# Value products between the attention heads, the slot clearing moved, and query and key tails written in pairs

## The chip, the cores and the metric

One core of a Trainium2 chip runs the whole program. The metric is device time in microseconds, the median of three runs.

## The reference

Thirty-two sequences of 165 tokens (36 image patches and a class token, then 128 text tokens) of width 192 go through one layer:

```python
h = concat([patch_embed(x) + pos, txt], axis=1)          # 32 x 165 x 192
q, k, v = split(layernorm(h) @ W_qkv + b_qkv, 3)          # 8 heads of 192 by a plain reshape
a = softmax(q @ k.T) / sqrt(192)
h = h + (a @ v) @ W_proj + b_proj
z = layernorm(h)
p = softmax(z @ gate_w.T)                                  # 8 experts, the best 2 of each token
w = top2(p) / sum(top2(p))                                 # 1650 places in each expert
h = h + sum over the two experts of w * (buf + (silu(g) * u) @ w2[e])   # buf = z in its place
# g, u = halves of (rmsnorm(2 * buf) * norm_w[e]) @ w13[e]
```

## The kernel before

A front stage embeds the image patches, writes the rows of all sequences to DRAM and splits the weights into high and low parts, since every product runs as three to five passes over such parts. Then GpSimd (POOL) issues nine DMAs that clear the expert slots, and fills the padding columns. The second stage takes one sequence in a turn: scores, softmax, transpose and value product of each of its eight heads, then the output projection, then query, key and value products of the next sequence, with the normalisation, routing and scatter of rows into expert slots beside it. Accumulators are five PSUM banks used as a ring, in an order fixed for each kind of turn; ScalarE (ACT) copies each result as the high part and VectorE (DVE) subtracts it for the low part, and a bank comes free when the later of the two is done. The value products of the next sequence go through DRAM (stored by chunks, loaded by heads). A third stage runs the eight experts, and the change leaves it as it is.

Of the kernel before, what the change touches and what calls it, by code (L numbers as in the profile page):

```python
# [34 lines left out]
COUNT_STEP = 8  # L35
XT_STEP = 8
V_CHUNKS = ((0,), (1,), (2, 3))
# [22 lines left out]
class Uses:  # L60
# [5 lines left out]
    def __init__(self, banks):  # L66
        pv = [("pv", g) for g in range(HEADS)]
# [3 lines left out]
        xt, y = [("xt", 0)], [("y", 0), ("y", 1)]  # L71
        turn = xt + [pv[5], v[0], pv[6], v[1], pv[7]] + v[2:4] + y + q + k + [("zt", 0), v[4], v[5], ("log", 0)] + v[6:]
        self.lists = {
            "before": xt + v + q + k,
            "first": pv[:5] + turn,
            "mid": pv[:5] + [("cnt", 0)] + turn,
            "last": pv[:5] + [("cnt", 0)] + pv[5:] + y + [("zt", 0), ("log", 0)],
            "after": [("cnt", 0)],
        }
        self.banks = banks  # L80
        assert len(self.lists["mid"]) % banks == 0
# [16 lines left out]
def build(nc, x, txt, tok_w, tok_b, cls_tok, pos_emb, w_qkv, b_qkv, w_proj, b_proj, gate_w, w13, w2, norm_w, out):  # L98
# [42 lines left out]
    with persistent:  # L141
# [6 lines left out]
        bank = [persistent.enter_context(nc.psum_tensor(f"bank{n}", [128, 512], F32)) for n in range(8)]  # L148
        ring = bank[:GB]
# [170 lines left out]
        q_doubled = sem("q_doubled")  # L320
        o_doubled = [sem(f"o_doubled{t}") for t in range(2)]
# [65 lines left out]

        def runs_of(g):
# [7 lines left out]
            return runs  # L396

# [44 lines left out]
        def _(sp):  # L442
            def load_w(dst, src, third, signal):


                if third == 2:
                    sp.dma_start(dst, src).then_inc(signal, 16)
                    return
                to = dst.rearrange("p (n c) -> p n c", c=2 * D)
                of = src.rearrange("p (n k d) -> p n k d", k=2, d=D)  # L450
                for k in range(2):
                    sp.dma_start(to[:, :, 128 * k:128 * k + 128], of[:, :, k, 0:128]).then_inc(signal, 16)
                    sp.dma_start(to[:, :, 256 + D1 * k:256 + D1 * k + D1], of[:, :, k, 128:D]).then_inc(signal, 16)  # L453


# [15 lines left out]
            def store_images(r):  # L471
                sp.wait_ge(emb_ready, GRID * (r + 1))
                for s in range(SEQS):
                    first = (r * SEQS + s) * S + 1
                    dst = h_rows[first:first + IMG_T - 1, :].rearrange("(h w) d -> h w d", w=GRID)
                    sp.dma_start(dst, emb[s * GRID:(s + 1) * GRID, :, :]).then_inc(emb_stored, 16)
# [5 lines left out]
            for s in range(SEQS):  # L482
                sp.dma_start(pos[s * GRID:(s + 1) * GRID, :], pos_rows).then_inc(image_args_loaded, 16)
# [9 lines left out]
            for n in range(3):  # L493
                rows = W // (2 * D)
                load_w(bias_raw[n * rows:(n + 1) * rows, :], b_qkv[n * W:(n + 1) * W].rearrange("(n c) -> n c", c=2 * D), n, bias_loaded)
            sp.wait_ge(w_low, 1)
            load_third(2)
            sp.wait_ge(token_bias, 2)
            sequences = h_rows[0:N, :].rearrange("(b s) d -> b s d", s=S)
# [15 lines left out]
            sp.dma_start(proj_bias[:], b_proj.rearrange("(a d) -> a d", a=1).to_broadcast([T0, D])).then_inc(const_loaded, 16)  # L515
            with nc.allow_non_contiguous_dma(reason="few small columns"):
                gate_cols = gate_w.rearrange("e d -> d e")
                sp.dma_start(gate_t[:, 0, :], gate_cols[0:128, :]).then_inc(const_loaded, 16)
                sp.dma_start(gate_t[0:D1, 1, :], gate_cols[128:D, :]).then_inc(const_loaded, 16)
                norm_c = norm_w.rearrange("e d -> d e")  # L520
                sp.dma_start(norm_cols[:, 0, :], norm_c[0:128, :]).then_inc(const_loaded, 16)
                sp.dma_start(norm_cols[0:D1, 1, :], norm_c[128:D, :]).then_inc(const_loaded, 16)
                sp.dma_start(norm_cols[D1:2 * D1, 1, :], norm_c[128:D, :]).then_inc(const_loaded, 16)
            store_images(RT - 1)
            sp.wait_ge(emb_stored, 16 * (B + 1))
# [14 lines left out]
            def store_v(b, turn, part, t):  # L540

                for n in range(4 * t, 4 * t + 4):
                    if n == 2 and part != "before":
                        double_o(turn, part, 1)
                    sp.wait_ge(ring_dve, position(part, turn, ("v", n), "d"))
                    sp.dma_start(v_chunk(n), v_out[0:V_TOKENS[t][1], n % V_SLOTS].bitcast(F32)).then_inc(v_stored[n], 16)
# [22 lines left out]

            def turn(i, part, two_follow=True):  # L570
                if part != "first":
                    sp.wait_ge(h_mid_ready, i)
                load_v(i, 1)
# [4 lines left out]
                load_tokens(sp, h_res, i, res_loaded)  # L578
                double_o(i, part, 0)
                if part == "last":  # L580
                    double_o(i, part, 1)
                else:
                    for loaded in v_loaded:
                        sp.wait_ge(loaded, i * 64 + 64)
                    store_v(i + 1, i, part, 0)
                    sp.wait_ge(ring_full, position(part, i, ("pv", HALF - 1)))
                    load_v(i + 1, 0)
                    if two_follow:
                        next_h(i + 2)
                sp.wait_ge(h_mid_ready, i + 1)  # L590
                for t in range(2):
                    for first, m in ((0, 80), (80, (T1 if t else T0) - 80)):
                        sp.dma_start(out[bass.ds(i * S + (T0 * t + first), m), :],
                                     h_mid[first:first + m, t, :]).then_inc(h_mid_stored, 16)
                if part != "last":
                    double_q(i, part)
                    store_v(i + 1, i, part, 1)

            sp.wait_ge(stage1_done, 4)
            sp.wait_ge(pads_ready, 2)  # L600
            load_tokens(sp, h_in, 0, h_loaded)
            store_v(0, 0, "before", 0)
            load_v(0, 0)
            store_v(0, 0, "before", 1)
            double_q(0, "before")
            next_h(1)
# [16 lines left out]
            turn(LAST, "last", two_follow=False)  # L623
            sp.wait_ge(rows_scattered, 64 * B)
# [23 lines left out]
        def _(pool):  # L648
# [32 lines left out]
            pool.wait_ge(emb_stored, 16 * (B + 1))  # L681
# [47 lines left out]
            def rank(b, first):  # L729
# [31 lines left out]

            def normed(g, i):
# [5 lines left out]
            def turn(i, part, start, two_follow=True):  # L768
                step.turn(start)
                for g in range(HEADS):  # L770
                    normed(g, i)
                    if g in (2, 3) and part != "last":
                        ln1_apply(g - 2)
                if part != "first":
                    rank(i - 1, False)
                residual(i)
                if part != "first":
                    scatter(i - 1)
                wait(ln2_stats, i + 1)
                rs_start(1)  # L780
                rs_polish(1).then_inc(ln2_rs, 1)
                rms_scale(i)
# [5 lines left out]
            pads = [q_h[:, :, ROWS:], q_l[:, ROWS:], q_l1[:], o_l1[:], k_h[:, ROWS:], k_l[:, ROWS:], k_hl[:, ROWS:],  # L788
                    xt_h[:], xt_l[:], xt_l1[0:64, :], h_in[:], h_res[:], base[:], z_row[:], pt2_h[:, :, :, SP:], pt2_l[:, :, :, SP:]]
# [14 lines left out]
            step(rs_polish(0))  # L804
            at += step.n
# [1100 lines left out]
```

## Time and profile before

| | before |
|---|---|
| median of 3 runs | 2623.43 us (2617.48 to 2642.18) |
| profiled execution: time, span | 2595.98 us, 2594.2 us |
| mean granted TensorE clock | 0.901 of full speed |
| busy PE, PEld | 2194.5 us (85%), 2085.1 us (80%) |
| busy DVE, ACT, POOL | 1560.5 us (60%), 1212.8 us (47%), 1161.3 us (45%) |
| PE busy per 60 us, from 1180 to 1360 us | 55.06, 54.60, 55.53 us |

The front ends, and the turns begin, near 210 us; the turns end near 2035 us, and the experts take the rest. A chain of waits follows the work that ended last back through what released it; "issue" is time in which the engine waited for nothing that the profile shows.

### The profile page before, as it was taken

The numbers are of one execution on the slowest core, as the hardware profiler recorded it, in microseconds if no ns is written. First come the engines' busy times: TensorE is split into PE (matmuls) and PEld (weight loads), VectorE is DVE, ScalarE is ACT, GpSimd is POOL, SyncE is SP. The second block draws the span as 40 slices with busy tenths as digits, with TensorE's granted clock in tenths as the row PEclk, the third lists the DMA queues.
The fourth block names the chain that finished last, engine by engine and source line by source line (L and its number), as shares of the span: only waits on it lengthen the run. The fifth ranks groups of instructions, "written<-read, shape, count | busy, mean of one in ns | idle before, by whom it ended". The sixth has DMA issues, their size and how long they took to land.

```text
span 2594.2 us, 58933 instructions
## 1 busy us (share of the span) xinstructions
PE 2194.5 (85%) x18574; PEld 2085.1 (80%) x18574; DVE 1560.5 (60%) x5133; ACT 1212.8 (47%) x3988; POOL 1161.3 (45%) x2170
## 2 busy tenths in 40 slices
PE   3208999898999998999999899999999688999997
PEld 2208988888888888888888888888888578888887
DVE  2404656666666666666666666666666466666664
ACT  2204445545554554455545545545455244444443
POOL 0111344434444444344444434444443446767677
PEclk9656989989999999899999989889998789999999
DMA  6553444444434434344444434434443333333332
GB/s 161 129 138 80 108 108 101 96 99 100 111 98 108 116 94 101 95 110 97 109 116 97 102 97 110 95 91 103 118 102 94 75 64 64 66 66 64 64 67 28
DMA packets 302984, 249.28 MB, mean 96 GB/s; under 512 B 91391, under 2 KB 293715, under 8 KB 302876
## 3 DMA queue, kind: packets, MB, share of 16 engines
q1 hardware_dynamic: 257644, 217.42, 33.9%
q0 software_dynamic: 45296, 31.31, 7.4%
q8 instruction: 23, 0.38, 0.1%
q14 instruction: 21, 0.17, 0.0%
HBM read 121.53 MB, written 108.18 MB: 89 GB/s over the span
## 4 chain that ended last, share of the span: by engine, by line
PE 33%; issue 32%; POOL 21%; DVE 6%; DMA 3%; SPq 2%; POOLq 1%; ACT 1%; DVEq 0%; ACTq 0%
PE bank L1525 29%; POOL slot_rows L753 7%; POOL probs L766 2%; PE bank L1690 2%; POOL tick L649 2%; POOL rs L697 2%; DVE zs L1447 1%; PE bank L1808 1%; DMA slot_rows<-z_row,slot_i 1%; SPq L453 1%; DMA bias_raw<-in_L_attn_b_qkv 1%; POOL h_res L759 1%; POOL rms L723 1%; POOLq L437 1%; DVE zs L1446 1%
## 5 line engine op out<-in xcount | busy, mean ns | idle before, releaser
L766 POOL TENSOR_TENSOR probs<-probs,row_inv 83x330 f32<-83x330 f32 x256 | 187.7, 733 | 574.2 <-DVE row_inv L1275 574.2
L1525 PE MATMUL bank<-pt_h,v_h 83*128 83x168 f32 (+1 forms) x1024 | 285.5, 281 | 0.4 <-issue 0.4
L1525 PE MATMUL bank<-pt_l,v_h 83*128 83x168 f32 (+1 forms) x1024 | 273.7, 269 | 0.0
L1525 PE MATMUL bank<-pt_h,v_l 83*128 83x168 f32 (+1 forms) x1024 | 271.8, 269 | 0.0
L943 ACT ACTIVATE probs<-bank,neg_max 83x165 f32<-83x165 f32 x512 | 197.6, 391 | 134.3 <-DVE neg_max L1271 134.3
L753 POOL DMA_INDIRECT slot_rows<-z_row,slot_i x128 | 219.8, 1717 | 46.3 <-issue 37.5
L649 POOL TENSOR_TENSOR tick<-tick 1x1 f32<-1x1 f32 x331 | 69.9, 218 | 355.6 <-DVE slot_i L1266 129.5
L836 POOL DMA_INDIRECT out_rows<-y_out,token_i x128 | 205.9, 1609 | 47.8 <-issue 38.7
L1525 PE MATMUL bank<-k_h,q_h 128*83 128x166 f32 x512 | 139.4, 272 | 101.1 <-DVE k_hl L1177 57.6
L928 ACT ACTIVATE v_out<-bank 96x384 fp32r<-96x384 f32 (+1 forms) x256 | 124.5, 487 | 213.4 <-PE bank L1525 203.4
L1185 DVE SCALAR_TENSOR_TENSOR v_out<-bank,v_out 96x384 fp32r<-96x384 f32 (+1 forms) x256 | 139.0, 552 | 129.9 <-ACT v_out L928 128.1
L1525 PE MATMUL bank<-xt_h,wq_h 128*128 128x166 f32 x768 | 212.1, 276 | 3.0 <-DVE v_out L1185 3.0
L1525 PE MATMUL bank<-xt_h,wq_hl 128*128 128x166 f32 x768 | 214.1, 279 | 0.0
L1525 PE MATMUL bank<-xt_l,wq_hb 128*128 128x166 f32 x768 | 213.8, 278 | 0.0
L1525 PE MATMUL bank<-xt_l,wq_h 128*128 128x166 f32 x768 | 213.5, 278 | 0.0
L1525 PE MATMUL bank<-xt_h,wq_l 128*128 128x166 f32 x768 | 213.2, 278 | 0.0
L911 ACT CAST q_h<-bank 128x330 fp32r<-128x330 f32 x128 | 61.9, 484 | 288.4 <-PE bank L1525 288.4
L1525 PE MATMUL bank<-zst_h,up_w 128*128 128x416 f32 x512 | 185.0, 361 | 2.6 <-DVE zst_l L1460 2.6
L1525 PEld LDWEIGHTS bank<-k_h,q_h 128*83 128x83 f32 x512 | 89.1, 174 | 121.6 <-issue 71.7
L1525 PEld LDWEIGHTS bank<-pt_h,v_h 83*128 83x128 f32 (+1 forms) x1024 | 179.7, 176 | 1.3 <-DVE o_l L1289 0.6
L1525 PE MATMUL bank<-zst_l,up_w 128*128 128x416 f32 x512 | 180.2, 352 | 0.0
L1271 DVE TENSOR_REDUCE neg_max<-bank 83x2 f32<-83x330 f32 x256 | 127.0, 496 | 86.3 <-PE bank L1525 76.7
(253 smaller groups left out, 8452.9 us busy)
## 6 DMA issues: line engine op xcount, KB each, us to landing
v_rows<-v_out SPq DMA_DIRECT2D x128, 288.0 KB, 2.7
v_h<-v_rows SPq DMA_DIRECT2D x128, 288.0 KB, 4.1
v_l<-v_rows SPq DMA_DIRECT2D x128, 288.0 KB, 5.8
v_rows<-v_out SPq DMA_DIRECT2D x128, 240.0 KB, 2.4
q_h<-q_h SPq DMA_DIRECT2D x32, 330.0 KB, 3.3
slot_rows<-empty_row POOLq DMA_DIRECT2D x8, 1313.0 KB, 24.4
zs_in<-slot_rows SPq DMA_DIRECT2D x32, 328.2 KB
up_raw<-in_L_ffn_w SPq DMA_DIRECT2D x8, 768.0 KB, 6.4
```

What stands on the lines that cost most here:

```text
L649: wait = carried(pool, 0, lambda to: nc.gpsimd.tensor_tensor(to, tick[0:1, 0:1], tick[0:1, 0:1], ALU.add))
L697: step(nc.gpsimd.tensor_tensor(y, v, minus_half[0:T0, 0:2], ALU.pow))
L753: pool.indirect_dma_start(out=slot_rows, out_offset=bass.IndirectOffsetOnAxis(ap=slot_i[0:m, t, k:k + 1], axis=0), in_=z_row[0:m, t, :], i ...
L766: nc.gpsimd.tensor_tensor(p, p, row_inv[:, g, :].unsqueeze(2).to_broadcast([T0, 2, S]), ALU.mult).then_inc(probs_ready, 1)
L836: pool.indirect_dma_start(out=out, out_offset=bass.IndirectOffsetOnAxis(ap=token_i[:, c, t:t + 1], axis=0), in_=y_out[:, c % 2, t, :], in_ ...
L911: nc.scalar.copy(pairs[:, :, 2 * n:2 * n + 2], src[:, 0:2, 0:S].rearrange("p k s -> p s k"))
L928: nc.scalar.activation(v_out[0:m, n % V_SLOTS, 0, :], src[0:m, 0:2 * D], ACT.Copy, scale=float(D) ** -0.5).then_inc(ring_act, 1)
L943: last = nc.scalar.activation(probs[:, g % 3, t, 0:S], src[:, t, 0:S], ACT.Exp, bias=neg_max[:, g, t:t + 1], accum_out=row_sum[:, g, t:t + 1])
L1185: nc.vector.scalar_tensor_tensor(low, src[0:m, 0:2 * D], float(D) ** -0.5, high.bitcast(F32), ALU.mult, ALU.subtract).then_inc(ring_dve, 1)
L1271: nc.vector.tensor_reduce(neg_max[:, g, :].unsqueeze(2), src[:, :, 0:S], AXIS.X, ALU.max, negate=True).then_inc(max_ready, 1)
L1525: last = nc.tensor.matmul(dst, lhs, rhs, start=start and n == 0, stop=stop and n == len(pairs) - 1)
L1690: last = nc.tensor.transpose(probs_t_bank[0:T0, kt * SP + t * T0:kt * SP + (t + 1) * T0], probs[:, g % 3, t, kt * T0:(kt + 1) * T0], ident ...
```

## The change

The value products of the next sequence stand one to a head in steps 4 to 10 of the turn, where four stood at steps 8 to 10 and four behind the key products. The first half of the projection moves ahead of the last heads; the second half moves behind the key products, with the next sequence's first scores between its passes. Normalisation, gate and routing of a sequence, begun in its own turn before, all move to the turn of the next. POOL, which multiplied the eight heads in a row, now has second normalisation steps between heads 0 and 1 and between 2 and 3, and its rank and scatter behind head 7. ACT's queue issues the slot clearing, one DMA to a step of the first turn. Weight columns are arranged so that the third blocks of two neighbouring query or key chunks hold the tails of four heads; ACT and DVE write them with two operations for two chunks, reading two neighbouring banks at once. Front loads and stores are fewer and larger: weights are loaded as they lie, and rearranged where they are split. The diff, without the counters, the ring's lists and the lines that the kernel above shows:

```diff
-COUNT_STEP = 8
-XT_STEP = 8
-V_CHUNKS = ((0,), (1,), (2, 3))
+STEPS = range(2, 11)
...
+        def tail_banks(part, kind, n):
+            begin = {"before": 0, "first": uses.size("before")}.get(part, uses.size("before") + uses.size("first"))
+            first = (begin + uses.lists[part].index((kind, n - 1))) % GB
+            assert first + 1 < GB
+            return ring_banks[:, first:first + 2, 2 * SP:2 * SP + S].rearrange("p k s -> p s k")
...
-                for s in range(SEQS):
-                    sp.dma_start(img[s * GRID:(s + 1) * GRID, :, :], src[s]).then_inc(images_loaded, 16)
+                for g in range(GRID):
+                    sp.dma_start(img[g * SEQS:(g + 1) * SEQS, :, :], src[:, g]).then_inc(images_loaded, 16)
...
-                load_w(raw[:, 0, :], w_qkv[0:128, cols], n, w_loaded[n])
+                sp.dma_start(raw[:, 0, :], w_qkv[0:128, cols]).then_inc(w_loaded[n], 16)
                 for half in range(2):
-                    load_w(raw[half * D1:(half + 1) * D1, 1, :], w_qkv[128:D, cols], n, w_loaded[n])
+                    sp.dma_start(raw[half * D1:(half + 1) * D1, 1, :], w_qkv[128:D, cols]).then_inc(w_loaded[n], 16)
...
+            def store_tokens(b):
+                sp.wait_ge(h_mid_ready, b + 1)
+                for t in range(2):
+                    for first, m in ((0, 80), (80, (T1 if t else T0) - 80)):
+                        sp.dma_start(out[bass.ds(b * S + (T0 * t + first), m), :],
+                                     h_mid[first:first + m, t, :]).then_inc(h_mid_stored, 16)
             def turn(i, part, two_follow=True):
+                load_v(i, 1)
+                if two_follow:
+                    next_h(i + 2)
                 if part != "first":
...
+                    store_tokens(i - 1)
+                load_tokens(sp, h_res, i, res_loaded)
                 if part == "last":
                     sp.wait_ge(ring_full, position("mid", LAST - 1, ("v", 7)))
                     load_expert(0)
...
+                    double_o(i, part, 0)
+                    double_o(i, part, 1)
+                    return
+                for loaded in v_loaded:
+                    sp.wait_ge(loaded, i * 64 + 64)
+                store_v(part, i, 0, 1, 2, 3)
                 double_o(i, part, 0)
...
+                store_v(part, i, 4)
+                sp.wait_ge(ring_full, position(part, i, ("pv", HALF - 1)))
+                load_v(i + 1, 0)
+                store_v(part, i, 5)
+                double_o(i, part, 1)
+                if part == "first":
                     double_q(i, part)
...
+                store_v(part, i, 6)
+                if part != "first":
+                    double_q(i, part)
+                store_v(part, i, 7)
...
-            for e in range(E):
-                dst = slot_rows[e * SLOTS:(e + 1) * SLOTS, :].rearrange("(t p) d -> p t d", p=TM)
-                pool.dma_start(dst, empty_row[:].unsqueeze(1).to_broadcast([TM, CHUNKS * TILES, ROW])).then_inc(slots_cleared, 16)
-            pool.dma_start(out[N:N + SLOTS, :].rearrange("(t p) d -> p t d", p=TM),
-                           empty_row[:, 0:D].unsqueeze(1).to_broadcast([TM, CHUNKS * TILES, D])).then_inc(slots_cleared, 16)
...
+            def ln2_scale(b):
+                wait(ln2_stats, b + 1)
+                rs_start(1)
+                rs_polish(1).then_inc(ln2_rs, 1)
...
             def turn(i, part, start, two_follow=True):
                 step.turn(start)
...
+                follows = part != "first"
+                normed(0, i)
+                if follows:
+                    ln2_scale(i - 1)
+                normed(1, i)
                 residual(i)
...
+                normed(2, i)
+                if follows:
+                    rms_scale(i - 1)
+                normed(3, i)
+                normed(4, i)
                 if two_follow:
                     ln1_start(i + 2)
                     step(rs_polish(0))
+                normed(5, i)
+                if two_follow:
+                    for t in range(2):
+                        ln1_apply(t)
+                normed(6, i)
+                normed(7, i)
+                if follows:
+                    rank(i - 1)
+                    scatter(i - 1)
                 return step.n
...
             def qk_high(i, part, kind, n):
                 src = use(part, i, (kind, n))
...
+                src = src[:, 0:2 * SP].rearrange("p (k s) -> p s k", k=2)
                 main, pair = (q_h[:, 0, :], q_h[:, 1, :]) if kind == "q" else (k_h, k_hl)
...
+                by_token = lambda t: t[:, 0:ROWS].rearrange("p (s j) -> p s j", j=HEADS)
+                last = nc.scalar.copy(by_token(main)[:, :, 2 * n:2 * n + 2], src[:, 0:S, :])
+                if n % 2:
+                    a.wait_ge(main_low, (0 if part == "before" else i * 4 + 4) + 2 * (kind == "k") + n // 2 + 1)
+                    ends = tail_banks(part, kind, n)
+                    for half in range(2):
+                        js = slice(2 * (n - 1) + 2 * half, 2 * (n - 1) + 2 * half + 2)
+                        last = nc.scalar.copy(by_token(pair)[0:64, :, js], ends[64 * half:64 * half + 64])
+                last.then_inc(ring_act, 1)
...
+            def clear_slots(e):
+                dst = slot_rows[e * SLOTS:(e + 1) * SLOTS, :].rearrange("(t p) d -> p t d", p=TM)
+                a.dma_start(dst, empty_row[:].unsqueeze(1).to_broadcast([TM, CHUNKS * TILES, ROW])).then_inc(slots_cleared, 16)
+            def clear_out():
+                a.dma_start(out[N:N + SLOTS, :].rearrange("(t p) d -> p t d", p=TM),
+                            empty_row[:, 0:D].unsqueeze(1).to_broadcast([TM, CHUNKS * TILES, D])).then_inc(slots_cleared, 16)
...
+                follows, leads = part != "first", part != "last"
+                exps(i, 0)
+                exps(i, 1)
+                for s in STEPS:
+                    if part == "first" and s - 2 < E:
+                        clear_slots(s - 2)
+                    if part == "first" and s == HEADS + 2:
+                        clear_out()
+                    if s == 2 and leads:
+                        xt_high(i, part, i + 1)
                     if s < HEADS + 2:
                         probs_t_h(i, s - 2)
                     if s < HEADS:
                         exps(i, s)
...
+                    if s == 7 and follows:
+                        route_exps(i - 1)
+                    if s >= 3:
                         o_high(i, part, s - 3)
...
+                    if s == 5 and follows:
+                        zt_evac(part, i, i - 1)
+                    if s >= 4 and leads and (follows or s < 10):
+                        v_evac(i, part, i + 1, s - 4)
+                if leads:
                     for n in range(4):
                         qk_high(i, part, "q", n)
+                    if not follows:
+                        v_evac(i, part, i + 1, 6)
                     for n in range(4):
                         qk_high(i, part, "k", n)
...
             def qk_low(i, part, kind, n):
                 src = use(part, i, (kind, n))
...
+                src = src[:, 0:2 * SP].rearrange("p (k s) -> p s k", k=2)
                 hm, lm, pair = (q_h[:, 0, :], q_l, q_h[:, 1, :]) if kind == "q" else (k_h, k_l, k_hl)
...
+                by_token = lambda t: t[:, 0:ROWS].rearrange("p (s j) -> p s j", j=HEADS)
                 js = slice(2 * n, 2 * n + 2)
...
+                last = nc.vector.tensor_tensor(by_token(lm)[:, :, js], src[:, 0:S, :], by_token(hm)[:, :, js].bitcast(F32), ALU.subtract)
+                if n % 2 == 0:
+                    last.then_inc(main_low, 1)
+                else:
+                    ends = tail_banks(part, kind, n)
+                    for half in range(2):
+                        js = slice(2 * (n - 1) + 2 * half, 2 * (n - 1) + 2 * half + 2)
+                        dst = by_token(q_l1)[0:64, :, js] if kind == "q" else by_token(pair)[64:128, :, js]
+                        last = nc.vector.tensor_tensor(dst, ends[64 * half:64 * half + 64], by_token(pair)[0:64, :, js].bitcast(F32), ALU.subtract)
+                    last.then_inc(ring_dve, 2)
...
+                follows, leads = part != "first", part != "last"
+                maxes(i, 0)
+                if follows:
+                    last_tokens(i - 1)
+                maxes(i, 1)
+                invs(i, 0)
+                if follows:
+                    stat(1, h_mid, i - 1, ln2_stats)
+                for s in STEPS:
+                    if s < HEADS:
                         maxes(i, s)
...
+                    if s <= HEADS:
                         invs(i, s - 1)
...
+                    if s == 2 and leads:
+                        xt_low(i, part)
                     if s < HEADS + 2:
                         probs_t_l(i, s - 2)
...
+                    if s == 3 and follows:
+                        ln2_apply(i - 1, isinstance(i, int) and i == 1)
+                    if follows:
+                        if s == 7:
+                            choose_likelihood(i - 1)
+                        if s == 8:
+                            choose_most(0)
                             choose_first(0)
...
+                        if s == 9:
                             choose_most(1)
...
+                        if s == 10:
                             choose_first(1)
...
                             choose_weights()
...
+                    if s >= 3:
                         o_low(i, part, s - 3)
...
+                    if s == 6 and follows:
+                        route_logits(part, i, i - 1)
+                    if s == 9:
+                        first_tokens(i, part)
+                    if s >= 4 and leads and (follows or s < 10):
+                        v_low(i, part, s - 4)
+                    if s == 4 and two_follow:
+                        ln1_stat(i + 2)
+                if leads:
+                    for n in range(4):
+                        qk_low(i, part, "q", n)
+                if follows:
+                    route_counts(part, i, i - 1)
+                elif leads:
+                    v_low(i, part, 6)
+                if leads:
+                    qk_low(i, part, "k", 0)
+                    qk_low(i, part, "k", 1)
+                if follows:
                     route_slots(i - 1)
...
+                if leads:
+                    qk_low(i, part, "k", 2)
+                    qk_low(i, part, "k", 3)
                     v_low(i, part, 7)
...
+            def project(i, part, t, between=None):
+                pe.wait_ge(ring_dve, position(part, i, ("pv", HEADS - 1 if t else HALF), "d"))
+                dst = use(part, i, ("y", t))
+                m = T1 if t else T0
+                pairs, doubled = [], []
+                for j in range(HEADS):
+                    rows = slice(T0 * t, T0 * t + m)
+                    oh, ol, ohh, ol1 = o_h[:, 0, j, rows], o_l[:, j, rows], o_h[:, 1, j, rows], o_l1[:, j, rows]
+                    pairs += [(oh, wp_h[:, j, :]), (oh, wp_l[:, j, :]), (ol, wp_h[:, j, :]), (ol1, wp_hl[:, j, :])]
+                    doubled.append((ohh, wp_hl[:, j, :]))
+                if between:
+                    passes(dst[0:m, 0:D], pairs[:16], stop=False)
+                    between()
+                    passes(dst[0:m, 0:D], pairs[16:], start=False, stop=False)
+                else:
                     passes(dst[0:m, 0:D], pairs, stop=False)
...
+                pe.wait_ge(o_doubled[t], i * 16 + 16)
+                passes(dst[0:m, 0:D], doubled, start=False).then_inc(ring_full, 1)
+            def first_scores(i, part):
+                def run():
                     pe.wait_ge(q_doubled, i * 16 + 32)
                     pe.wait_ge(ring_dve, position(part, i, ("k", 3), "d"))
                     scores(i + 1, 0)
...
+                return run
+            def turn(i, part):
+                follows, leads = part != "first", part != "last"
+                for s in STEPS:
+                    if s < HEADS:
+                        scores(i, s)
+                    if s == 2 and leads:
+                        xt(i, part, i + 1)
+                    if s < HEADS + 2:
+                        probs_turn(i, s - 2)
+                    if s >= 3:
+                        pv(i, part, s - 3)
+                    if s == 5 and follows:
+                        zt(part, i, i - 1)
+                    if s == 6 and follows:
+                        gate(part, i, i - 1)
+                    if s == 9:
+                        project(i, part, 0)
+                    if s >= 4 and leads and (follows or s < 10):
+                        v_product(i, part, s - 4)
+                if not leads:
+                    counting(part, i, i - 1)
+                    project(i, part, 1)
+                    return
+                for n in range(4):
+                    qk(i, part, "q", n)
+                if follows:
+                    counting(part, i, i - 1)
+                else:
                     v_product(i, part, 6)
...
+                for n in range(4):
+                    qk(i, part, "k", n)
+                v_product(i, part, 7)
+                project(i, part, 1, first_scores(i, part))
+                scores(i + 1, 1)
```

## Rows read from the trace of the kernel before

**Rows 1.** Chain of waits, front to first head: start us, us, what.
```profile
111.46 1.44 POOL slot_rows L688
...
119.97 42.39 issue
...
171.91 10.00 DMA h_in<-h_rows
...
187.46 0.80 PE bank L1630 x4
...
230.38 0.74 POOL probs L766
```

**Rows 2.** The same view, the turn of sequence 30.
```profile
1934.91 6.71 DMA slot_rows<-z_row,slot_i
...
1963.14 0.74 POOL probs L766
```

**Rows 3.** Waits of TensorE, 260 to 2030 us: total us, times, longest us.
```profile
PE bank L1525 <- DVE k_hl L1177: 96.0, 89, 2.0
PE bank L1525 <- ACT probs L943: 41.6, 31, 1.4
```

More of the change, by code:

```diff
@@ L70, in __init__, with turn @@
         v = [("v", n) for n in range(8)]
-        xt, y = [("xt", 0)], [("y", 0), ("y", 1)]
-        turn = xt + [pv[5], v[0], pv[6], v[1], pv[7]] + v[2:4] + y + q + k + [("zt", 0), v[4], v[5], ("log", 0)] + v[6:]
-        self.lists = {
[L74 to L78, printed above, removed]
+        xt, y, routing = [("xt", 0)], [("y", 0), ("y", 1)], [("zt", 0), ("log", 0), ("cnt", 0)]
+        def turn(follows, leads):
+            uses = []
+            for s in STEPS:
+                uses += xt if s == 2 and leads else []
+                uses += [("pv", s - 3)] if s >= 3 else []
+                uses += routing[0:1] if s == 5 and follows else []
+                uses += routing[1:2] if s == 6 and follows else []
+                uses += y[0:1] if s == 9 else []
+                uses += [v[s - 4]] if s >= 4 and leads and (follows or s < 10) else []
+            if not leads:
+                return uses + routing[2:] + y[1:]
+            return uses + q + (routing[2:] if follows else v[6:7]) + k + v[7:] + y[1:]
+        self.lists = {
+            "before": xt + v[:4] + q + v[4:5] + k + v[5:],
+            "first": turn(False, True),
+            "mid": turn(True, True),
+            "last": turn(True, False),
+            "after": routing,
         }
@@ L386, in position, with pieces @@
             return begin + (seq.index(name) + 1)
+        def pieces(dst, src, third):
+            dst = dst[:, third * W:(third + 1) * W]
+            if third == 2:
+                return [(dst, src)]
+            dst = dst.rearrange("p (n c) -> p n c", c=2 * D)
+            src = src.rearrange("p (n k d) -> p n k d", k=2, d=D)
+            both = lambda t: t.rearrange("p n (k d) -> p n k d", k=2)
+            four = lambda t: t.rearrange("p (g b) c -> p g b c", b=2)
+            tails_ = src.rearrange("p n k d -> p (n k) d").rearrange("p (g h b) d -> p g h b d", h=2, b=2)
+            return [(both(dst[:, :, 0:256]), src[:, :, :, 0:128])] + [
+                (four(dst)[:, :, b, 256:].rearrange("p g (h d) -> p g h d", h=2), tails_[:, :, :, b, 128:D]) for b in range(2)]
         def runs_of(g):
@@ L396, in runs_of, with ended, last_bank @@
             return runs
+        def ended(turn, e=None):
+            if isinstance(turn, int) and turn == LAST:
+                return uses.count(e).start(LAST) + uses.size("last", e)
+            return uses.count(e).start(turn + 1)
+        def last_bank(turn):
+            n = uses.size("before") + uses.size("first")
+            if isinstance(turn, int) and turn == LAST:
+                n += uses.size("last")
+            return ring[(n - 1) % GB]
         def part_of(turn):
@@ L491, in _ @@
                 load_images(r)
-            for n in range(3):
-                rows = W // (2 * D)
-                load_w(bias_raw[n * rows:(n + 1) * rows, :], b_qkv[n * W:(n + 1) * W].rearrange("(n c) -> n c", c=2 * D), n, bias_loaded)
+            paired = 2 * W // (2 * D)
+            pairs = b_qkv[0:2 * W].rearrange("(n k d) -> n k d", k=2, d=D)
+            sp.dma_start(bias_raw[0:paired, 0:256].rearrange("n (k d) -> n k d", k=2), pairs[:, :, 0:128]).then_inc(bias_loaded, 16)
+            for b in range(2):
+                ends = b_qkv[0:2 * W].rearrange("(g h b d) -> g h b d", h=2, b=2, d=D)[:, :, b, 128:D]
+                sp.dma_start(bias_raw[b:paired:2, 256:].rearrange("n (h d) -> n h d", h=2), ends).then_inc(bias_loaded, 16)
+            sp.dma_start(bias_raw[paired:, :], b_qkv[2 * W:3 * W].rearrange("(n c) -> n c", c=2 * D)).then_inc(bias_loaded, 16)
             sp.wait_ge(w_low, 1)
             load_third(2)
+            sp.dma_start(proj_bias[:], b_proj.rearrange("(a d) -> a d", a=1).to_broadcast([T0, D])).then_inc(const_loaded, 16)
+            with nc.allow_non_contiguous_dma(reason="few small columns"):
+                gate_cols = gate_w.rearrange("e d -> d e")
+                sp.dma_start(gate_t[:, 0, :], gate_cols[0:128, :]).then_inc(const_loaded, 16)
+                sp.dma_start(gate_t[0:D1, 1, :], gate_cols[128:D, :]).then_inc(const_loaded, 16)
+                norm_c = norm_w.rearrange("e d -> d e")
+                sp.dma_start(norm_cols[:, 0, :], norm_c[0:128, :]).then_inc(const_loaded, 16)
+                sp.dma_start(norm_cols[0:D1, 1, :], norm_c[128:D, :]).then_inc(const_loaded, 16)
+                sp.dma_start(norm_cols[D1:2 * D1, 1, :], norm_c[128:D, :]).then_inc(const_loaded, 16)
             sp.wait_ge(token_bias, 2)
-            sequences = h_rows[0:N, :].rearrange("(b s) d -> b s d", s=S)
             sp.dma_start(sequences[:, 0, :], cls[:]).then_inc(emb_stored, 16)
@@ L514, in _ @@
             sp.dma_start(wq_hb[96:97, :].bitcast(F32), bias_l[:].bitcast(F32)).then_inc(bias_placed, 16)
[L515 to L523, printed above, removed]
             store_images(RT - 1)
-            sp.wait_ge(emb_stored, 16 * (B + 1))
+            sp.wait_ge(emb_stored, 16 * (GRID * RT + 1))
             sp.wait_ge(text_copied, 32)
@@ L538, in head_rows, with store_v @@
                 return bass.AP(tensor=v_rows.tensor, offset=first * D, ap=[[D, LOAD], [S * D, HALF], [1, D]])
[L540 to L544, printed above, removed]
+            def store_v(part, turn, *chunks):
+                for n in chunks:
                     sp.wait_ge(ring_dve, position(part, turn, ("v", n), "d"))
-                    sp.dma_start(v_chunk(n), v_out[0:V_TOKENS[t][1], n % V_SLOTS].bitcast(F32)).then_inc(v_stored[n], 16)
+                    sp.dma_start(v_chunk(n), v_out[0:V_TOKENS[n // 4][1], n % V_SLOTS].bitcast(F32)).then_inc(v_stored[n], 16)
             def load_v(b, t):
@@ L727, in rms_scale, with rank @@
                 step(nc.gpsimd.tensor_tensor(z_row[:, :, ROW - 1], y, u, ALU.mult), carry=True)
-            def rank(b, first):
+            def rank(b):
                 pool.wait_ge(counts_ready, b + 1)
@@ L769, in turn @@
                 step.turn(start)
[L770 to L775, printed above, removed]
-                residual(i)
[L777 to L782, printed above, removed]
+                follows = part != "first"
[3 more added lines that the diff above has]
+                normed(1, i)
+                residual(i)
+                normed(2, i)
[3 more added lines that the diff above has]
+                normed(4, i)
                 if two_follow:
@@ L804, in _ @@
             step(rs_polish(0))
+            for t in range(2):
+                ln1_apply(t)
             at += step.n
-            n0 = turn(0, "first", at)
+            at += turn(0, "first", at)
             pool.wait_ge(slots_cleared, 16 * (E + 1))
-            n_mid = n0 + 11
-            with pool.Fori(1, LAST - 1) as i:
-                assert turn(i, "mid", (i - 1) * n_mid + (at + n0)) == n_mid, step.n - n0
-            at = at + n0 + (LAST - 2) * n_mid
+            n_mid = turn(1, "mid", at)
+            with pool.Fori(2, LAST - 1) as i:
+                assert turn(i, "mid", (i - 2) * n_mid + (at + n_mid)) == n_mid
+            at += (LAST - 2) * n_mid
             at += turn(LAST - 1, "mid", at, two_follow=False)
@@ L814, in _ @@
             step.turn(at)
-            rank(LAST, False)
+            ln2_scale(LAST)
+            rms_scale(LAST)
+            rank(LAST)
             scatter(LAST)
@@ L1007, in _ @@
             turn(LAST, "last")
+            zt_evac("after", LAST, LAST)
+            route_exps(LAST)
             def up_high(e, u):
@@ L1295, in y_evac, with last_tokens, ln2_apply @@
                     v.wait_ge(h_mid_stored, i * 64)
-                for t in range(2):
-                    src = use(part, i, ("y", t))
-                    m = T1 if t else T0
-                    nc.vector.tensor_tensor(h_mid[0:m, t, :], src[0:m, 0:D], h_res[0:m, t, :], ALU.add).then_inc(ring_dve, 1)
-                v.wait_ge(ring_dve, position(part, i, ("y", 1), "d"))
+                src = use(part, i, ("y", 0))
+                nc.vector.tensor_tensor(h_mid[:, 0, :], src[0:T0, 0:D], h_res[0:T0, 0, :], ALU.add).then_inc(ring_dve, 1)
+            def last_tokens(b):
+                v.wait_ge(ring_full, ended(b))
+                src = last_bank(b)
+                nc.vector.tensor_tensor(h_mid[0:T1, 1, :], src[0:T1, 0:D], h_res[0:T1, 1, :], ALU.add).then_inc(ring_dve, 1)
+                v.wait_ge(ring_dve, ended(b, "d"))
                 nc.vector.memset(r1[:, 5], 0.0).then_inc(h_mid_ready, 1)
-            def ln2_apply(i, part):
+            def ln2_apply(i, earliest):
                 v.wait_ge(ln2_rs, i + 1)
-                if part != "first":
+                if not earliest:
                     v.wait_ge(rows_scattered, i * 64)
@@ L1338, in turn @@
                             choose_weights()
-                        if s == COUNT_STEP:
-                            route_counts(part, i, i - 1)
-                    if s == XT_STEP and nxt:
-                        xt_low(i, part)
-                    if s >= HEADS:
-                        o_low(i, part, s - 3)
-                        for n in V_CHUNKS[s - HEADS] if nxt else []:
-                            v_low(i, part, n)
-                if part != "first":
-                    route_slots(i - 1)
@@ new lines, in turn @@
+                    if s == 6 and follows:
[7 more added lines that the diff above has]
+                if leads:
+                    for n in range(4):
+                        qk_low(i, part, "q", n)
[3 more added lines that the diff above has]
+                    v_low(i, part, 6)
@@ L1389, in _ @@
             xt_low(0, "before")
-            for n in range(8):
+            for n in range(4):
                 v_low(0, "before", n)
-            for kind in "qk":
-                for n in range(4):
-                    qk_low(0, "before", kind, n)
+            for n in range(4):
+                qk_low(0, "before", "q", n)
+            v_low(0, "before", 4)
             ln1_stat(1)
-            for g in range(3):
-                maxes(0, g)
-            for g in range(2):
-                invs(0, g)
-            n0 = turn(0, "first", at)
-            n_mid = n0 + 11
-            with v.Fori(1, LAST - 1) as i:
-                assert turn(i, "mid", (i - 1) * n_mid + (at + n0)) == n_mid, step.n - n0
-            at = at + n0 + (LAST - 2) * n_mid
+            for n in range(4):
+                qk_low(0, "before", "k", n)
+            for n in range(5, 8):
+                v_low(0, "before", n)
+            at += turn(0, "first", at)
+            n_mid = turn(1, "mid", at)
+            with v.Fori(2, LAST - 1) as i:
+                assert turn(i, "mid", (i - 2) * n_mid + (at + n_mid)) == n_mid
+            at += (LAST - 2) * n_mid
             at += turn(LAST - 1, "mid", at, two_follow=False)
@@ L1407, in _ @@
             step.turn(at)
+            last_tokens(LAST)
+            stat(1, h_mid, LAST, ln2_stats)
+            ln2_apply(LAST, False)
+            route_logits("after", LAST, LAST)
+            choose_likelihood(LAST)
+            choose_most(0)
             choose_first(0)
@@ L1757, in _ @@
             xt(0, "before", 0)
-            for n in range(8):
+            for n in range(4):
                 v_product(0, "before", n)
-            for kind in "qk":
-                for n in range(4):
-                    qk(0, "before", kind, n)
+            for n in range(4):
+                qk(0, "before", "q", n)
+            v_product(0, "before", 4)
+            for n in range(4):
+                qk(0, "before", "k", n)
+            for n in range(5, 7):
+                v_product(0, "before", n)
@@ L1763, in _ @@
             pe.wait_ge(q_doubled, 16)
             pe.wait_ge(ring_dve, position("before", 0, ("k", 3), "d"))
-            for g in range(2):
-                scores(0, g)
+            scores(0, 0)
+            v_product(0, "before", 7)
+            scores(0, 1)
             turn(0, "first")
@@ L1770, in _ @@
             turn(LAST, "last")
+            zt("after", LAST, LAST)
+            gate("after", LAST, LAST)
             counting("after", LAST, LAST)
```

232 lines of the change are left out of this document (46 added, 186 removed).

## The prediction

> Two stretches bound the kernel where the change acts: the gap ahead of the first sequence, and TensorE's own work in the turns.
>
> In the front the chain runs through GpSimd. Clearing begins at 111.46 us and the first transpose runs at 187.46 us, 76 us later, with 42.39 us in which GpSimd waits while its nine clearing DMAs are issued [rows 1]. The change takes these DMAs off it. Padding, the load of the first tokens (10.00 us there) and their normalisation stay, about 25 us. So some 50 us go, and a few more through fewer front DMAs; I give back about 10 us, since the same bytes now move during the first turn beside the value loads, issued by ACT. Front: 45 us less.
>
> The head product of head 0 starts at 230.38 us for sequence 0 and 1963.14 us for sequence 30 [rows 1, 2]: 57.8 us a turn. TensorE waits 96.0 us for the low key parts and 41.6 us for the exponentials [rows 3], 4.4 us a turn over 31 turns. Fewer tail operations and the first scores moved between projection passes remove the first, value products between heads the second. At most that gives 137 us. But the new order puts work in GpSimd's path: rank and scatter come right before the next turn's head 0, and normalisation between heads 0 and 1 and 2 and 3, where TensorE has no value product yet to fill in; the scatter's 6.71 us [rows 2] must land before VectorE may write the normalised rows. I expect about half to come back so: 2 to 2.2 us a turn stay, 65 us.
>
> Together 110 us: 2513 us.
>
> The strongest way to end slower is that scatter, normalisation and VectorE's wait stand in series ahead of the heads and cost 7 us a turn, not the 2 us that I allow, which after the front's gain gives about 2660 us.
>
> I predict 2513 us, 2440 to 2590 us, with 0.86 for faster by over 1%, 0.09 for within 1% and 0.05 for slower by over 1%.

## The result and the profile after

The changed kernel takes 2678.34 us, median of four runs (2669.41 to 2691.61), beside 2622.77 us before: 1.0207 times, 95% interval 1.0149 to 1.0265. It is slower. In the profiled executions the span goes from 2594.2 to 2676.0 us. The profiled execution of the kernel before was 27 us faster than its median, so the differences below add up to 82 us, where the medians are 56 us apart. Of the seven executions of the kernel before that ran beside the experiments, three were slow, over 1.5% above the fastest; the ratios given there leave them out and go by about 2610 us.

GpSimd's product of head 0 marks the start of a sequence in both traces. Cut there, the two spans differ as follows (us; the last column is the difference):

| stretch | before | after | |
|---|---|---|---|
| start to head 0 of the first sequence | 230.4 | 130.5 | -99.9 |
| first turn (to head 0 of the second sequence) | 64.2 | 91.0 | +26.8 |
| next 30 turns | 1721.0 | 1853.8 | +132.8 |
| one such turn | 57.4 | 61.8 | +4.4 |
| last turn, end of routing, experts | 578.6 | 600.7 | +22.1 |

The front pays more than was hoped, and the 30 like turns eat all of it. Busy times after, from the page (PE is TensorE, PEld its weight loads):

```profile
PE 2205.6 (82%) x18574; PEld 2121.9 (79%) x18574; DVE 1454.7 (54%) x4881; ACT 1125.4 (42%) x3744; POOL 1142.1 (43%) x2150
```

DVE executes 252 instructions less and is busy 1454.7 us in place of 1560.5; ACT is busy 87 us less. That alone did not shorten the span. The 30 turns, before and then after (the columns are the stretch, its length, busy time of PE, PEld, DVE, ACT and POOL with instruction counts, granted clock, DMA share, GB/s):

```profile
294.63:2015.60 1720.97, 1569.64 (x14073) 1485.71 (x14072) 1102.46 (x4075) 892.65 (x3180) 743.04 (x1695) 0.93 0.42 103
```

```profile
221.47:2075.29 1853.82, 1582.11 (x14071) 1524.52 (x14069) 1011.68 (x3834) 810.07 (x2942) 733.75 (x1682) 0.88 0.38 95
```

Of the 132.8 us that the turns take longer, 120 us are idle time of PE (271.7 us in place of 151.3) and 12 us busy time. The waits of PE after, in the same stretch (us in total, times, longest), answer to [rows 3]:

```profile
PE bank L1773 <- POOL probs L809: 215.7, 90, 5.4
PE bank L1608 <- DVE k_hl L1252: 55.8, 30, 1.9
```

The wait for the low key parts fell from 96.0 to 55.8 us and that for the exponentials is gone. In their place stands one for GpSimd's (POOL) product, 215.7 us, 7.2 us a turn, three times in each. POOL's own instructions at the start of one turn show which (start us, us; the bracket gives idle time ahead and who ended it):

```profile
1951.74 1.40 POOL L791 DMA_INDIRECT slot_rows<-z_row,slot_i  x1 [0.30 <-issue]
1953.16 0.75 POOL L809 TENSOR_TENSOR probs<-probs,row_inv 83x330 f32<-83x330 f32 x1
...
1956.43 0.73 POOL L809 TENSOR_TENSOR probs<-probs,row_inv 83x330 f32<-83x330 f32 x1
1964.06 0.99 POOL L797 TENSOR_TENSOR h_res<-h_res,proj_bias 83x384 f32<-83x384 f32 x1 [6.89 <-DMA h_res<-h_rows]
1965.01 0.73 POOL L809 TENSOR_TENSOR probs<-probs,row_inv 83x330 f32<-83x330 f32 x1
```

Heads 0 and 1 run at 1953.16 and 1956.43 us. Then POOL stands 6.89 us, until the residual rows (h_res) of this sequence have landed, adds the projection bias to them, and only then multiplies head 2. VectorE had what head 2 needs nine microseconds earlier:

```profile
1955.88 0.15 DVE L1350 RECIPROCAL row_inv<-row_sum 83x2 f32<-83x2 f32 x1
```

Over the whole run POOL is idle 228.2 us for these rows, in 32 turns of 32, 17.84 us of it in the first turn (the addition's own line; the heading line names the columns):

```profile
engine op xcount: duration ns min/median/max, first and last start us, forms
L797 POOL TENSOR_TENSOR h_res<-h_res,proj_bias x32: 987/987/992, 150.5 to 2086.3; 83x384 f32<-83x384 f32 x32
its engine sat idle before it (us, times) until:
  DMA h_res<-h_rows: 228.2, 32
```

Why the rows are late is read from the sync queue (SPq) in the same turn:

```profile
1948.57 0.30 SPq L582 DMA_DIRECT2D v_rows<-v_out  x1
1954.10 0.85 SPq L589 DMA_DIRECT2D v_h<-v_rows  x2
1954.98 1.05 SPq L589 DMA_DIRECT2D v_l<-v_rows  x2
1956.33 0.88 SPq L389 DMA_DIRECT2D h_in<-h_rows  x2
1957.41 1.75 SPq L610 DMA_DIRECT2D out_rows<-h_mid  x4
1959.35 0.87 SPq L389 DMA_DIRECT2D h_res<-h_rows  x2
```

The queue stores the last value chunk at 1948.57 us, waits until it has landed, and then issues the value load, the next tokens' load and four stores of finished rows; the residual load comes last, at 1959.35 us. The chain that ended last, one turn on, is just this loop:

```profile
2010.02 5.19 DMA v_rows<-v_out
...
2020.24 4.73 DMA h_res<-h_rows
2025.04 0.99 POOL h_res L797
2026.02 0.70 POOL probs L809
2026.86 0.82 PE bank L1773 x4
```

Busy time in slices of 4 us at a turn's end and start, after (columns as above):

```profile
1951.00:1955.00 4.00, 3.04 (x39) 2.91 (x38) 2.71 (x13) 1.59 (x7) 3.52 (x6) 1.00 0.34 66
1955.00:1959.00 4.00, 2.01 (x14) 1.88 (x13) 1.35 (x4) 1.61 (x9) 1.78 (x7) 0.79 0.88 229
1959.00:1963.00 4.00, 2.65 (x18) 2.43 (x17) 2.58 (x11) 0.86 (x4) 0.00 (x0) 0.50 0.79 187
1963.00:1967.00 4.00, 1.11 (x7) 1.14 (x7) 0.00 (x0) 0.26 (x1) 2.72 (x5) 0.50 0.01 2
1967.00:1971.00 4.00, 4.00 (x22) 3.77 (x22) 1.19 (x5) 1.97 (x10) 1.78 (x7) 0.51 0.00 0
```

While PE waits, first for head 1 and then for head 2, the granted clock falls to 0.50, the lower of its two levels (1.2 of 2.4 GHz), and the first products behind the wait run at it too. Which of the two waits has this price is told by the experiments.

The front answers to [rows 1]:

```profile
88.59 0.89 DVE probs L1458
...
100.17 0.80 PE ring_banks L1713 x4
...
164.40 7.03 ACTq L1024
```

The first transposes run at 100.17 us, not 187.46 us. The first line is VectorE's first instruction of the second stage. The clearing DMAs are now issued by ACT in the first turn; five of the nine hold its queue for 6.9 to 9.0 us each, as in the last line, which is on the chain: that is part of the 26.8 us by which this turn is longer.

### The profile page after: what moved, and what is told of

Read it like the earlier page. It is cut to its first block, busy times and chain, and to the rows that moved or that the text cites. A ratio compares the mean times of both kernels' runs of the same rounds, so it can differ in the third digit from the quotient of the medians.

```text
span 2676.0 us, 58257 instructions
## 1 busy us (share of the span) xinstructions
PE 2205.6 (82%) x18574; PEld 2121.9 (79%) x18574; DVE 1454.7 (54%) x4881; ACT 1125.4 (42%) x3744; POOL 1142.1 (43%) x2150
## 4 chain that ended last, share of the span: by engine, by line
issue 36%; PE 31%; POOL 17%; DVE 7%; DMA 3%; ACT 3%; SPq 1%; POOLq 1%; ACTq 0%; DVEq 0%
PE ring_banks L1608 20%; PE bank L1608 7%; POOL slot_rows L791 7%; POOL probs L809 3%; PE bank L1773 2%; DVE zs L1530 1%; DMA bias_raw<-in_L_attn_b_qkv 1%; ACT probs L1001 1%; POOL rs L735 1%; POOL tick L693 1%; DMA h_res<-h_rows 1%; DVE zs L1529 1%; POOL out_rows L890 1%; DVE o_l L1364 1%; DMA v_rows<-v_out 1%
## 5 line engine op out<-in xcount | busy, mean ns | idle before, releaser
L1608 PE MATMUL ring_banks<-pt_h,v_h 83*128 83x168 f32 (+1 forms) x1024 | 307.7, 302 | 0.6 <-issue 0.6
L1608 PE MATMUL ring_banks<-pt_l,v_h 83*128 83x168 f32 (+1 forms) x1024 | 295.4, 290 | 0.0
L1608 PE MATMUL ring_banks<-pt_h,v_l 83*128 83x168 f32 (+1 forms) x1024 | 294.8, 290 | 0.0
L1608 PE MATMUL ring_banks<-xt_h,wq_h 128*128 128x166 f32 x768 | 213.2, 278 | 2.2 <-DVE q_l L1252 2.2
L1608 PE MATMUL ring_banks<-xt_l,wq_hb 128*128 128x166 f32 x768 | 213.9, 279 | 0.0
L1608 PE MATMUL ring_banks<-xt_l,wq_h 128*128 128x166 f32 x768 | 212.6, 277 | 0.0
L1608 PE MATMUL ring_banks<-xt_h,wq_l 128*128 128x166 f32 x768 | 212.4, 277 | 0.0
L1608 PE MATMUL ring_banks<-xt_h,wq_hl 128*128 128x166 f32 x768 | 212.4, 277 | 0.0
L1608 PEld LDWEIGHTS ring_banks<-pt_h,v_h 83*128 83x128 f32 (+1 forms) x1024 | 199.8, 195 | 1.8 <-issue 0.9
L1608 PEld LDWEIGHTS ring_banks<-pt_h,v_l 83*128 83x128 f32 (+1 forms) x1024 | 199.1, 194 | 0.0
```

The costliest lines, as they stand in the source:

```text
L1608: last = nc.tensor.matmul(dst, lhs, rhs, start=start and n == 0, stop=stop and n == len(pairs) - 1)
```

## The experiments

Theory: the residual load, issued late on the sync queue, holds POOL ahead of head 2. Rival, named ahead of the result: POOL's own series at the start of a turn (scatter, then normalisation between the heads) is too long. All four kernels are edits of the changed kernel, run on one chip beside the kernel before, which took 2624.11 us there (2622.77 us in the first measurement). The changed kernel itself was not run again beside them.

**The addition moved behind head 4** (late_add)

```diff
                 normed(1, i)
-                residual(i)
                 normed(2, i)
...
                 normed(4, i)
+                residual(i)
```

> GpSimd adds the projection bias to the residual rows behind head 4 instead of between heads 1 and 2; nothing else differs from the changed kernel. If the residual load is the cause (GpSimd stands 6.9 us a turn ahead of head 2 until the rows land, TensorE waits 4.2 us there): the wait for head 2 goes, the turn falls from 61.8 to about 57.5 us, some 130 us less in all, about 0.98 of the kernel before. If GpSimd's own series of scatter and normalisation is the cause, the wait moves to the next head, the turn stays above 60.5 us and less than 40 us go.

Measured: 2545.06 us, 0.9752 of before (0.9665 to 0.9838). A turn takes 57.5 us, the 30 turns 1723.9 us. POOL's wait for the rows is gone but for one, and PE's wait for POOL falls from 215.7 to 87.9 us in the 30 turns:

```profile
  DMA h_res<-h_rows: 2.4, 1
```

```profile
PE bank L1773 <- POOL probs L809: 87.9, 62, 2.2
```

One line moved on POOL turns the change from 2.1% slower to 2.5% faster. The ceiling of 40 us that was set for the rival is passed by far.

**The load issued first** (early_load)

```diff
+                if part != "first":
+                    sp.wait_ge(h_mid_ready, i)
+                load_tokens(sp, h_res, i, res_loaded)
                 load_v(i, 1)
                 if two_follow:
                     next_h(i + 2)
                 if part != "first":
                     store_tokens(i - 1)
-                load_tokens(sp, h_res, i, res_loaded)
```

> GpSimd keeps its order; the sync queue issues the load of the residual rows first in the turn, as soon as the sums of the sequence before are taken, ahead of the value load, the next tokens' load and the stores of the finished rows. If the residual load is the cause: it lands before GpSimd comes to it, the 6.9 us wait goes, and the time is within 25 us of the run that moves the addition. If GpSimd's series is the cause: less than 40 us go.

Measured: 2553.93 us, 0.978 of before (0.9693 to 0.9867), 9 us from the run above; a turn takes 57.8 us. Here POOL's order is the changed kernel's, and only the sync queue's order differs: the other loads and the stores now come behind the residual load. POOL's idle time for the rows falls from 228.2 to 39.5 us, and PE's wait for POOL is that of the run above:

```profile
  DMA h_res<-h_rows: 39.5, 30
```

```profile
PE bank L1775 <- POOL probs L811: 87.2, 60, 2.2
```

So it is the late load, not the place of the addition as such.

**The inverse deviation behind head 1, the addition left** (scale_later)

```diff
                 normed(0, i)
-                if follows:
-                    ln2_scale(i - 1)
                 normed(1, i)
+                if follows:
+                    ln2_scale(i - 1)
```

> The addition stays between heads 1 and 2 and the load where it is; the inverse deviation of the second normalisation moves from before head 1 to behind it. If the residual load is the cause: head 1 comes 2 to 3 us earlier, but GpSimd then waits the longer for the rows, and the time stays within 0.7% of the changed kernel (1.014 to 1.028 of before). If GpSimd's series is the cause: TensorE's 2.0 us wait for head 1 goes, about 60 us in all, and the kernel comes to about 0.998 of before.

Measured: 2678.45 us, 1.0265 of before (1.0174 to 1.0357), the changed kernel's time within what is measured. PE's wait for POOL in the 30 turns is even longer, 252.6 us, and a turn takes 61.2 us:

```profile
PE bank L1773 <- POOL probs L809: 252.6, 60, 8.4
```

Two waits a turn instead of three, the longest 8.4 us: head 1 comes earlier, and TensorE waits the longer for head 2. POOL itself does not, as had been expected, wait longer for the rows (219.2 us, 228.2 in the changed kernel), since the moved steps still stand ahead of the addition. The move is not without effect, though: over the 30 turns PE is busy 62 us less, and idle 45 us more (316.8 us in place of 271.7):

```profile
224.06:2061.00 1836.94, 1520.11 (x14071) 1463.97 (x14069) 1007.76 (x3834) 807.09 (x2942) 734.98 (x1682) 0.92 0.39 96
```

The rival alone does not explain the slower time.

**Both moves** (late_add_scale_later)

> Both moves together: the addition behind head 4, and the inverse deviation behind head 1. If the residual load is the cause and GpSimd's series a second, smaller one: the series shows its price only here, about 1.5 to 2 us a turn, 45 to 60 us below the run that moves the addition alone. If the series costs nothing once the load's wait is gone: within 15 us of that run.

Measured: 2500.77 us, 0.9582 of before (0.9489 to 0.9675), 44 us below the first run; a turn takes 56.3 us. So the series has a price once the load's wait is gone, short of what was expected: 44 us, not 45 to 60, and 1.1 us a turn, not 1.5 to 2. But it is not paid in waiting:

```profile
PE bank L1773 <- POOL probs L809: 93.7, 63, 3.3
```

PE waits no less than the 87.9 us of the first run. What differs is the clock. The same 30 turns, first in the run with the addition alone moved, then with both:

```profile
217.50:1941.40 1723.90, 1579.96 (x14072) 1528.66 (x14069) 1014.00 (x3834) 812.12 (x2942) 733.94 (x1682) 0.91 0.41 103
```

```profile
216.20:1906.00 1689.80, 1529.77 (x14071) 1470.92 (x14069) 1008.99 (x3834) 808.88 (x2942) 734.72 (x1682) 0.95 0.42 105
```

The same 14,071 or 14,072 matmuls are busy 50 us less, at a mean granted clock of 0.95 and not 0.91. The four kernels side by side part the two causes (the 30 turns, us):

| | PE busy | PE idle |
|---|---|---|
| changed | 1582.1 | 271.7 |
| addition behind head 4 | 1580.0 | 143.9 |
| inverse deviation later | 1520.1 | 316.8 |
| both moves | 1529.8 | 160.0 |

Moving the addition takes 128 us of idle time away (157 us with the inverse deviation later) and leaves the busy time almost as it was (2 us less, 10 us more). Moving the inverse deviation takes 62 us of busy time away (50 us with the addition moved) and adds 45 us (16 us) of idle time.

The spans of all six kernels, cut as above (us):

| | to first head 0 | first turn | 30 turns | rest |
|---|---|---|---|---|
| before | 230.4 | 64.2 | 1721.0 | 578.6 |
| changed | 130.5 | 91.0 | 1853.8 | 600.7 |
| addition behind head 4 | 132.6 | 85.0 | 1723.9 | 596.9 |
| load first | 132.9 | 84.8 | 1734.8 | 599.5 |
| inverse deviation later | 129.9 | 94.1 | 1836.9 | 604.2 |
| both moves | 131.0 | 85.2 | 1689.8 | 593.6 |

## Why the prediction was wrong

The prediction was 110 us faster, 2513 us; the kernel is about 2% slower, 2678.34 us beside 2622.77 us. The main cause is one load. In each turn, which takes one sequence, GpSimd multiplies the softmax of eight heads by the inverse of its sums, and TensorE goes on with what it has multiplied. The sync queue loads the sequence's residual rows behind a wait for a stored value chunk, the value load, the next tokens' load and four stores; GpSimd now adds a bias to these rows between heads 1 and 2 and stands some 7 us a turn for them (228.2 us in 32 turns), while the softmax sums of head 2 are long ready. TensorE waits for head 2. With the addition moved behind head 4, and nothing else, the kernel took 2545.06 us, 0.975 of before; with the load issued first and the addition left, 2553.93 us, 0.978. The 30 like turns behind the first fell from 1853.8 to 1723.9 and 1734.8 us.

GpSimd went through its instructions in order, and the one that waited for a DMA held all behind it: in one turn the inputs of head 2's product were ready at 1956 us and GpSimd was through with head 1 at 1957 us, but it stood 6.89 us for the rows and ran head 2 at 1965 us, right behind the addition. The Trainium skill, TensorE: Matmul & The Clock Gate, section "Architectural detail: the array is 16× 32×32, not 1× 128×128", says that GpSimd's queue is strictly first in, first out for each of its cores; this turn agrees with that, with its 6.89 us.

Point by point:

- *The front gives 45 us less.* Right in kind, too small. The first transposes run 87 us earlier (100.17, not 187.46 us) and head 0 of the first sequence 100 us earlier. The prediction kept 25 us for padding, first load and normalisation behind the clearing; from VectorE's first instruction of the second stage at 88.59 us to the transposes it is 11.6 us. The front itself also ends some 23 us earlier (88.59 against 111.46 us, where the clearing began before), for which "a few more" had been allowed. For the clearing, now beside the first turn, 10 us were given back; that turn is 26.8 us longer. ScalarE (ACT) issues it, and its queue stood 6.9 to 9.0 us at five of the nine clearing DMAs, but the clearing is not all of it: with the addition moved behind head 4 the first turn is 6 us shorter. Net 73 us.
- *At most 137 us of waits can go from the turns.* The waits for the low key parts and the exponentials shrank from 136 to 56 us in the 30 like turns: that for the exponentials went, that for the low key parts only from 96.0 to 55.8 us. So 80 us went, and which part of the change took them was not tested.
- *About half comes back through GpSimd's path, 65 us stay.* This is the step that failed. Its list of what now stands in GpSimd's path named the scatter, the normalisation and the scatter's landing, and left out the addition to the residual rows, though the same edit moves that addition ahead of head 2 and its load to the end of the queue. The 30 turns came out 132.8 us longer instead of some 65 us shorter, and moving the addition alone took 129.9 us of that back. Nor does the step hold without this wait: with the addition moved, a turn takes 57.5 us, against 57.4 before (in an execution 27 us faster than that kernel's median), since 87.9 us of waits for GpSimd remain, about as much as the 80 us that went.
- *The way to end slower: scatter, normalisation and VectorE's wait in series, 7 us a turn, 2660 us.* Near in time and in place (GpSimd ahead of the heads), but with the wrong cause, so that its nearness is chance. Moving the inverse deviation of the second normalisation from before head 1 to behind it, alone, left the time at 2678.45 us. And VectorE's wait for the scatter to land, before it writes the normalised rows, came to 1.7 us in all 30 turns. With the load's wait gone the same move is worth 44 us (2500.77 us), 34 us of it in the 30 turns: a second, smaller cause that the first one hid. It is a cost of the clock and not of waiting: TensorE was busy 50 us less, and waited for GpSimd no less.

What remains open: the last turn with the end of routing is 22 us longer in the changed kernel and 15 to 26 us longer in the four edits of it that were run, and none of them takes that apart. The trace shows 8 us of it: once, behind the last sequence, TensorE waits 12.8 us for the normalised rows, for which VectorE waits 10.5 us until the scatter has landed, in place of 4.8 and 2.7 us before. Nor was the clearing tried elsewhere than in the first turn.

## What to carry to other kernels

When instructions are put between those that feed the busiest engine, list for each what it waits for, DMAs too, and follow that DMA back through the queue that issues it: an addition of 1 us held an engine for 7. A small operation with a late input belongs behind the work that others wait for, or its load belongs first in the queue. Test two suspected causes together as well as singly, since the larger wait can hide the smaller, and compare busy and idle time apart: one of the two moves here took idle time away, the other busy time.

## What the runs showed of the hardware

Equal waiting did not mean equal time. With the addition to the residual rows moved behind head 4 and the inverse deviation of the second normalisation behind head 1, TensorE waited for GpSimd 93.7 us in 30 turns, against 87.9 us with the addition alone moved, yet its busy time for the same products fell from 1579.96 to 1529.77 us, at a mean granted clock of 0.95 and not 0.91. With the addition left between heads 1 and 2 the same move took 62 us of busy time away (1582.11 to 1520.11 us), though TensorE then waited longer, 252.6 and not 215.7 us. The wait for head 2 by itself had no price in busy time: with it (the changed kernel) and without it (the addition moved) TensorE was busy 1582.11 and 1579.96 us.

The rows show where the clock differs. The columns are the stretch, its length, the busy time of TensorE, its weight loads, VectorE, ScalarE and GpSimd with instruction counts, the granted clock, the DMA share and GB/s. With the addition alone moved, in one turn (head 0 at 1194.15 us):

```profile
1193.00:1197.00 4.00, 2.05 (x25) 1.76 (x22) 2.99 (x14) 2.38 (x10) 3.51 (x8) 1.00 0.38 74
1197.00:1201.00 4.00, 2.70 (x16) 2.73 (x17) 1.35 (x5) 1.20 (x5) 1.76 (x4) 0.66 1.01 253
1201.00:1205.00 4.00, 4.00 (x28) 4.00 (x27) 2.10 (x9) 1.69 (x7) 2.85 (x10) 0.50 0.47 126
1205.00:1209.00 4.00, 4.00 (x26) 3.76 (x25) 2.08 (x11) 1.28 (x6) 0.00 (x0) 0.56 0.00 0
```

With both moved, at the same place of a turn (head 0 at 1234.02 us):

```profile
1233.00:1237.00 4.00, 3.24 (x39) 2.95 (x38) 3.33 (x15) 2.38 (x10) 2.25 (x5) 1.00 0.65 157
1237.00:1241.00 4.00, 3.43 (x39) 3.29 (x39) 2.67 (x10) 2.08 (x8) 2.27 (x9) 1.00 1.02 244
1241.00:1245.00 4.00, 2.63 (x26) 2.41 (x25) 3.02 (x15) 2.05 (x10) 2.52 (x9) 1.00 0.17 54
```

Over all 30 turns TensorE was busy 1.4 us of the first 4 us from head 0 on with the addition alone moved, and the granted clock of the first 16 us averaged 0.70; with both moved it was busy 2.9 us, and the clock averaged 0.87. So the clock fell lower where head 1 came late and TensorE stood for it. That it is this wait which lowers the clock is read from these rows and not shown by itself, since the move also shifts the waits behind head 1.
